# Signals and waits of the dense block, once per four runs

### What is the reference?

```python
h = layernorm_relu(x)
z_node = h @ Wn.T                                   # 12500 x 128
e = leaky_relu(z_node[src] @ a_src + z_node[dst] @ a_dst + z_edge @ a_e)
alpha = segment_softmax(e, dst)                     # one weight per edge
h = segment_sum(alpha[:, None] * z_node[src], dst)  # 12500 x 128
return x + h
```

### What does the change do?

VectorE signals `hot_set` after the last of four runs, not after each. TensorE waits once for a group of four runs, and once for its bank, then issues the four products and signals `piece_done` with the last. The counts that ScalarE and VectorE wait for are divided by four. All operations, their shapes and their buffers are as before.

```diff
--- before.py
+++ after.py
@@ -1397,7 +1397,7 @@
                 with act.Fori(0, n) as i:
                     act.wait_ge(h_done, i + 1)
                     for m in range(LASTQ):
-                        act.wait_ge(piece_done, i * P + (QUAD * (m + 1) + HOTS))
+                        act.wait_ge(piece_done, i * LASTQ + (m + 1 + HOTS // QUAD))
                         act.activation(piece_a[:, :, m * QUAD:(m + 1) * QUAD],
                                        ps_a[m % 4][:, 0:QUAD * HI].rearrange("p (s h) -> p h s", h=HI), ACT.Copy).then_inc(piece_copied, 1)
                         if m == LASTQ - 8:
@@ -1437,15 +1437,16 @@
                 pe.sem_inc(h_done, 1)
                 pe.wait_ge(z_in, 16)
                 pe.sem_inc(piece_copied, 4)
-                pe.sem_inc(piece_done, HOTS)
+                pe.sem_inc(piece_done, HOTS // QUAD)
                 with pe.Fori(0, n) as i:
-                    for k in range(P):
-                        pe.wait_ge(hot_set, i * P + (k + 1))
-                        if k % QUAD == 0:
-                            pe.wait_ge(piece_copied, i * LASTQ + (k // QUAD + 1))
-                        at = (k % QUAD) * HI
-                        pe.matmul(ps_a[k // QUAD % 4][:, at:at + HI], low_hot[:, k % HOTS, :], high_hot[:, k % HOTS, :],
-                                  start=True, stop=True).then_inc(piece_done, 1)
+                    for q in range(LASTQ):
+                        pe.wait_ge(hot_set, i * LASTQ + (q + 1))
+                        pe.wait_ge(piece_copied, i * LASTQ + (q + 1))
+                        for k in range(q * QUAD, (q + 1) * QUAD):
+                            at = (k % QUAD) * HI
+                            ins = pe.matmul(ps_a[q % 4][:, at:at + HI], low_hot[:, k % HOTS, :], high_hot[:, k % HOTS, :],
+                                            start=True, stop=True)
+                        ins.then_inc(piece_done, 1)
                     pe.wait_ge(dst_set, i + 1)
                     pe.matmul(ps_o[:, P:2 * P], dst_c[:, 0:1].to_broadcast([P, P]), ident[:, :], start=True, stop=True).then_inc(dst_turned, 1)
                     select(i + 1)
@@ -1487,8 +1488,8 @@
                 def hots(k):
 
                     v.tensor_scalar(low_hot[:, k % HOTS, :], count_row[:, :], digit_c[:, 0, k:k + 1], None, ALU.is_equal)
-                    v.tensor_scalar(high_hot[:, k % HOTS, :], count_row[:, 0:HI], digit_c[:, 1, k:k + 1], alpha_c[:, k:k + 1],
-                                    ALU.is_equal, ALU.mult).then_inc(hot_set, 1)
+                    return v.tensor_scalar(high_hot[:, k % HOTS, :], count_row[:, 0:HI], digit_c[:, 1, k:k + 1], alpha_c[:, k:k + 1],
+                                           ALU.is_equal, ALU.mult)
 
                 v.memset(base_next[:, :], 0.0).then_inc(d_const, 1)
                 v.wait_ge(d_const, 3)
@@ -1502,8 +1503,10 @@
                     v.wait_ge(v_chain, i * 7 + 7)
                     for k in range(P):
                         if k % QUAD == 0:
-                            v.wait_ge(piece_done, i * P + (k + QUAD))
-                        hots(k)
+                            v.wait_ge(piece_done, i * LASTQ + (k // QUAD + 1))
+                        ins = hots(k)
+                        if k % QUAD == QUAD - 1:
+                            ins.then_inc(hot_set, 1)
                         if k == HOTS:
                             v.tensor_scalar(dst_of[:, :], ps_n[:, 0:P], step_now[:, 0:1], None, ALU.is_equal).then_inc(dst_part, 1)
                         if k == HOTS + 1:
```

### What does the profiler show before the change?

One profiled execution on the slowest core, in us unless ns is written; L12 is line 12 of the kernel. 1 busy time (PEld: TensorE's weight loads), 2 busy tenths in 40 slices (PEclk: granted clock), 3 DMA queues, 4 the chain that ended last, 5 costly groups with the idle time before them and its releaser, 6 DMA issues. The chain is left out here.

```text
span 5175.5 us, 131836 instructions
## 1 busy us (share of the span) xinstructions
PE 3879.7 (75%) x30315; PEld 3436.2 (66%) x30315; DVE 3668.8 (71%) x17875; ACT 823.8 (16%) x2220; POOL 2969.4 (57%) x3061
## 2 busy tenths in 40 slices
PE   0177777777735777777608999999999788888887
PEld 0155555555624666666507998889999688888886
DVE  5466666666636999999968888888887555555555
ACT  0033333333420000000002222222222000000000
POOL 0165555555217777777487777777720777775200
PEclk9599999999766776776658888889888555555555
DMA  2244444444234777777524433434310677776546
GB/s 96 95 115 115 115 115 114 114 114 114 73 109 112 189 210 209 210 209 209 153 99 138 108 104 109 107 105 107 107 49 5 206 230 232 230 230 197 144 131 186
DMA packets 513784, 726.56 MB, mean 140 GB/s; under 512 B 100437, under 2 KB 362978, under 8 KB 512476
## 3 DMA queue, kind: packets, MB, share of 16 engines
q1 hardware_dynamic: 364524, 489.21, 30.3%
q0 software_dynamic: 74944, 141.94, 13.1%
q10 hardware_dynamic: 74182, 94.24, 5.0%
HBM read 553.76 MB, written 171.14 MB: 140 GB/s over the span
## 5 line engine op out<-in xcount | busy, mean ns | idle before, releaser
L953 POOL DMA_INDIRECT gath<-z_table,src_g x2125 | 2105.5, 991 | 695.8 <-issue 647.1
L1633 PE MATMUL ps_w<-hot,rows 128*128 128x64 f32 x4260 | 927.4, 422 | 190.2 <-DVE hot L1657 190.2
L1633 PEld LDWEIGHTS ps_w<-hot,rows 128*128 128x128 f32 x4260 | 914.1, 332 | 203.6 <-DVE hot L1657 203.6
L1036 PE MATMUL ps_q<-q_part,low_hot 128*128 128x98 bf16 x9375 | 724.0, 249 | 293.5 <-DVE low_hot L1068 280.9
L1036 PEld LDWEIGHTS ps_q<-q_part,low_hot 128*128 128x128 bf16 x9375 | 608.5, 121 | 409.1 <-DVE low_hot L1068 409.1
L1447 PE MATMUL ps_a<-high_hot,low_hot 128*128 128x98 f32 x4608 | 815.9, 333 | 25.0 <-DVE high_hot L1490 7.8
L1076 DVE SCALAR_TENSOR_TENSOR picked<-high_row,high_e,ps_q 128x98 bf16<-128x98 f32 x3125 | 788.2, 312 | 24.8 <-PE ps_q L1036 1.4
L1447 PEld LDWEIGHTS ps_a<-high_hot,low_hot 128*128 128x128 f32 x4608 | 717.6, 229 | 122.8 <-issue 45.3
L1490 DVE TENSOR_SCALAR high_hot<-count_row,digit_c,alpha_c 128x98 f32<-128x98 f32 x2304 | 786.2, 341 | 0.0
L576 POOL TENSOR_TENSOR product<-edge_f,v_edge 128x320 f32<-128x320 f32 x630 | 618.6, 1001 | 278.7 <-DVE r_e L689 268.7
L1489 DVE TENSOR_SCALAR low_hot<-count_row,digit_c 128x128 f32<-128x128 f32 x2304 | 655.9, 285 | 130.1 <-PE ps_a L1447 66.0
(11 more groups left out here) (299 smaller groups left out, 2495.1 us busy)
## 6 DMA issues: line engine op xcount, KB each, us to landing
rows<-stage SPq DMA_DIRECT2D x432, 320.0 KB
edge_f<-in_ea SPq DMA_DIRECT2D x636, 160.0 KB, 2.2
low_b<-lo_tab SPq DMA_DIRECT2D x625, 160.0 KB
stage<-gath ACTq DMA_DIRECT2D x243, 320.0 KB
stage<-gath SPq DMA_DIRECT2D x182, 320.0 KB
gath<-z_table,src_g POOLq DMA_INDIRECT x2125
ea<-in_ea SPq DMA_DIRECT2D x636, 40.0 KB, 1.8
xn<-in_x SPq DMA_DIRECT2D x1, 6250.0 KB
```

The costliest lines, as they stand in the source:

```text
L953: pool.indirect_dma_start(rows[:, j, :], None, z_table, bass.IndirectOffsetOnAxis(ap=src_g[:, t:t + 1], axis=0)).then_inc(rows_in, 16)
L1036: ins = pe.matmul(ps_q[u][:, j * HI:(j + 1) * HI], low_hot[:, u, j * P:(j + 1) * P], q_part[:, k, :], start=(k == 0), stop=(k == 2))
L1633: ins = pe.matmul(ps_s[u][:, 0:W], rows[:, u, j, :], hot[:, u, j, :], start=(j == 0), stop=(j == TILES - 1))
```

### How long did it take before?

| | before |
|---|---|
| time, median of 3 | 5161.78 us (5154.38 to 5162.1) |
| profiled execution, its own time | 5177.2 us |
| its span in the trace | 5175.5 us |
| mean granted TensorE clock, whole span | 0.752 |
| dense block, 2730 to 3990 us: busy PE / DVE / ACT | 1235.1 / 1079.4 / 306.3 us |
| dense block: granted clock | 0.87 |

### What was predicted before the run?

The prediction took VectorE to pace the run products, with no gain from fewer signals or waits. A longer tail in 18 batches added 13 us to 5162 us, making 5175 us, range 5154 to 5192 us.

### Did it help?

Run time stayed within half a per cent, up by 0.2%.

The changed kernel takes 5174.17 us (median of 20 runs) where the kernel before, run beside it, takes 5163.84 us: ratio 1.002, 95% interval 1.0013 to 1.0027. It is 10.3 us slower (the interval is 7 to 14 us).

A forecast was written before the change was run, and what follows sets the result against it.

The forecast's parts named there:

- VectorE sets the pace of the run products, so TensorE's waits are worth nothing.: Run products: VectorE works without a gap to its last `high_hot`, TensorE has time to spare; removing its waits gains nothing.
- A signal costs VectorE no time.: VectorE's `high_hot`: 0.24 us with a signal, as for weighted one-hots signalling once in five; no gain from dropping three of four.
- the way in which the kernel could have become faster: Signals delay VectorE 0.03 us each; 72 fewer save 2.2 us a batch, 39 us in 18, about 5136 us; chance faster 0.13.
- The row that stood for it before: Profile row of the later stage's weighted one-hot: five in 1.21 us with one signal, 0.24 us each, 64 columns against 98.
- The tail grows by 0.7 us at full clock and 1.5 us at half clock.: Batch end, behind VectorE's last pair: three more TensorE products, of 0.24 us at full clock or 0.48 us at half clock.
- the predicted 13: Lower end of the added tail over 18 batches, at 0.7 us each, in us; the upper end was 26 us.
- The lower end, all batches at full clock, is the likelier.: Of 13 to 26 us added by tails in 18 batches, 13 us was taken as likelier.
- The sum has the tail and nothing else.: Whole kernel: no gain from signals or waits, VectorE's own wait unchanged; only the tail is added, 5162 + 13 us.

### Why was the prediction right?

The main cause of the measured loss is the longer tail of each batch: behind VectorE's last pair of one-hots TensorE has four products to do where it had one. With single waits and signals put back for the last four runs of a batch alone, the kernel took 5161.01 us, ratio 0.9999 (0.999 to 1.0008) to the kernel before, against 1.002 (1.0013 to 1.0027) for the change as it is. (In that kernel's trace about half of the added tail is gone, 14.9 us in 18 batches where the change has 21.3 and the kernel before 7.2; the rest is made up for by the higher clock, of which more below.) From VectorE's end to TensorE's next step the trace of the change shows 0.94 us at full clock where it was 0.27 us.

*VectorE sets the pace of the run products, so TensorE's waits are worth nothing.* Right for the run products themselves. TensorE's waits for `high_hot` went from 7.8 us to 157.6 us in the trace, while the 96 runs of a batch that VectorE paces took 43.64 us before and 43.63 us after. What changed with the waits was the clock at the end of a batch, as told below.

*A signal costs VectorE no time.* Right, by the same two numbers: 72 of the 96 signals are gone and the stretch is 0.01 us shorter, which is nothing (it is 43.6 to 43.7 us in all seven traces); had each signal delayed VectorE by 0.03 us, the way in which the kernel could have become faster, it would have been 2.2 us shorter. The row that stood for it before, five weighted one-hots in 1.21 us with one signal, was read as 0.24 us each but holds the length of the last; from start to start they take 0.22 us, for 64 columns. In the trace of the changed kernel a `high_hot` takes 0.24 us from its start to the next start, with the signal and without. The Trainium skill, "VectorE: DVE Perf Modes", section "The DRAIN you can't avoid", reports eight copies that take as long with a signal after each as with one after the last, and says that "the semaphore costs nothing extra here". This trace agrees for `high_hot`.

*The tail grows by 0.7 us at full clock and 1.5 us at half clock.* The mechanism was right, and so was the first size: 0.27 to 0.94 us, 0.67 us more. At half clock it was 0.48 to 1.71 us, 1.23 us more; three runs take 0.41 us each there and not 0.48, since the stretch that gave 0.48 (15 passes in 3.63 us) went at VectorE's pace of 0.44 us a run and also held the length of its last pass. Over 18 batches the traces show 14.1 us more of tail, against the predicted 13.

*The lower end, all batches at full clock, is the likelier.* This had no row behind it, and the kernel before was not like that: in its two traces 23 of 36 batches had their tail at half clock. With that share the two sizes measured above make 18.5 us in 18 batches (an estimate). The sum came out near its lower end because the change raised the clock: in the two traces of the changed kernel 10 of 36 tails were at half clock and three in between.

*The sum has the tail and nothing else.* This was the gap. TensorE's clock at the end of a batch also changed, to the good: in two traces of the kernel before the selecting products took 1.9 us or more in 12 and 10 of 18 batches, in two of the changed kernel in 6 and 2. Those products and the long sum together became 9.5 us shorter (437.1 to 427.6 us). So the measured 10.3 us are not the predicted 13 us in pure form but a loss and a gain: in the traced executions, on average, 14.1 and 9.5 us, whose net is 4.6 us. Two traces of the changed kernel differ by 8.7 us in this sum, so its distance from 10.3 us says little. The timed executions also had the higher clock (0.762 over the whole span against 0.754 on one chip); what it gave back in them, in us, is open. That the time forecast, 5175 us, lies within 1 us of the measured 5174.17 us is thus in part luck: a tail reckoned at full clock, a gain that was not foreseen, and a start from a median of three, 5161.78 us, that the median of 20, 5163.84 us, later passed by 2.1 us.

That this gain comes with the grouping of the other runs, and not with the tail, two runs bear out, with one trace each. The kernel before with the wait for the last four runs alone put together took 5198.74 us, ratio 1.0068, though it has four products left at the end of a batch just as the change has; in its trace the selecting products took 1.9 us or more in 16 of 18 batches. The changed kernel with the last four runs single again, all others grouped, had 5 of 18. Grouping means fewer waits of TensorE and fewer signals of both engines; no run separates them.

Of a gain from fewer signals nothing was found: with VectorE's signal and TensorE's wait for it once per eight runs the time went up to 5187.21 us, ratio 1.0047 (1.0034 to 1.006).

### What carries over to other kernels?

A signal given once per group hands the consumer the last group as a whole: where the producer sets the pace and the next step hangs on the consumer, the group's length less one comes on top of every batch, here three products of 0.22 us at full clock and 0.41 us at half clock in each of 18 batches, and fewer signals buy nothing against it on an engine whose pace they don't touch. Group the signals inside a batch if they cost something, and give the last few singly, which here took the whole loss back. Before counting on a busy engine's waits, look at which engine works without a gap from the start of the stretch to its end: here VectorE, at 86% busy in the block, and not TensorE at 98%.

### What did the runs show of the hardware?

TensorE's clock at the end of a batch changed with the grouping of its waits and signals, at the same work and the same pace. With a wait for each run (in front of the weight loads 102 waits for VectorE of 0.20 us on average, and 201 pauses of 0.23 us that the trace puts down to no engine) the granted clock in the dense block was 0.87 in both traces and 22 of 36 batches ended with slow selecting products, of 1.9 us or more. With one wait per four runs (256 waits for VectorE of 0.79 us on average, and 23 such pauses) it was 0.90 and 0.91 in two traces, and 8 of 36 batches did. The Trainium skill, "TensorE: Matmul & The Clock Gate", section "A second HAM failure mode: psum-queue depth-cycling", tells of a kernel whose short, frequent pauses between groups of matmuls let the clock swing between its two levels. The traces agree that it swings, between 0.50 and 1.00 from one batch's end to another's; that the clock was full more often with fewer and longer pauses is seen here, and no run shows why.

At half clock a group of four products took 1.7 us, against the 1.75 us in which VectorE makes four pairs. TensorE can then stay about one group behind without a pause, and single waits at the end of the batch no longer shorten the tail: it was 1.6 to 1.8 us in six batches even with them, and in one of these a window at granted clock 0.50 shows TensorE busy for 3.60 of 3.60 us.
